# Self-attention in units of two heads, with scores and weighted values of several heads side by side on TensorE

### What does this kernel compute?

```python
x = x + xattn(_layernorm(x), ctx_2048, ...)
x = x + attn(_layernorm(x), Wq, bq, Wk, bk, Wv, bv, Wo, bo)      # B=2, S=256, E=512, H=16 heads of D=32
x = x + ffn(_layernorm(x), ...)

def attn(x, Wq, bq, Wk, bk, Wv, bv, Wo, bo):
    q, k, v = (proj(W, b) for each)                              # (x @ W.T + b) -> B, H, S, D
    scores = einsum('bhqd,bhkd->bhqk', q, k) / sqrt(D)
    scores = where(causal, -inf, scores) + alibi_bias(S)
    probs = softmax(scores)
    out = einsum('bhqk,bhkd->bhqd', probs, v)
    return out @ Wo.T + bo
```

### What does the change do?

A unit is now two heads (16 units). Scores of the two heads are issued in pairs on different row groups of TensorE, and the values of four heads (two units) column group beside column group. GpSimd multiplies the probabilities by the reciprocal sums, with a broadcast operand; VectorE computes only the reciprocals. The copies of the transposed probabilities go to VectorE in two of three units and to ScalarE in the third. Probabilities have three buffers, their transposes four; stages of up to five units are in flight. `s.p` and `s.s` move to other places in memory. The PSUM banks are 0 to 2 for scores, 3 to 6 for transposes and 7 for values.

```diff
@@ -511,10 +511,15 @@
     max_done, exp_done, probs_ready, pT_in_psum = sem("sa_max_done"), sem("sa_exp_done"), sem("sa_probs_ready"), sem("sa_pT_in_psum")
     pT_ready, av_done, oT_ready, out_in_psum = sem("sa_pT_ready"), sem("sa_av_done"), sem("sa_oT_ready"), sem("sa_out_in_psum")
     vec_step, pool_step, out_read = sem("sa_vec_step"), sem("sa_pool_step"), sem("sa_out_read")
+    recip_ready, pT_by_act = sem("sa_recip_ready"), sem("sa_pT_by_act")
     slopes = alibi_slopes()
     HC = P // AD
-    units = [(b, h) for b in range(B) for h in range(AH)]
+    units = [(b, hp) for b in range(B) for hp in range(AH // 2)]
+    N = len(units)
     W = S + P
+    on_act = lambda n: n % 3 == 2
+    by_act = lambda n: sum(on_act(k) for k in range(n + 1))
+    valid = lambda n: 0 <= n < N
 
     with nc.Block(no_gpsimd_drain=True) as block:
 
@@ -528,6 +533,12 @@
             own = Steps(pool_step)
             pool.wait_ge(stats_ready, QT)
             inverse_root_pool(pool, m.rstd[:, :], m.mv[:, :, 1], 1.0, LN_EPS, QT, m, own).then_inc(rstd_ready, 1)
+            for n in range(N):
+                pool.wait_ge(recip_ready, n + 1)
+                for t, (at, w) in enumerate(((0, S), (S, P))):
+                    p = r.p[:, n % 3, :, at:at + w]
+                    last = pool.tensor_tensor(p, p, spread(r.recips[:, n % 2, 2 * t:2 * t + 2], 2, w), ALU.mult)
+                last.then_inc(probs_ready, 1)
 
         @block.vector
         def _(dve):
@@ -564,30 +575,36 @@
                 dve.wait_ge(scores_done, n + 1)
                 if n >= 2:
                     dve.wait_ge(exp_done, n - 1)
-                dve.scalar_tensor_tensor(r.s[:, n % 2, :], r.rel[:, :], -slopes[units[n][1]], ps[:, n % 2, 0:W],
-                                         ALU.mult, ALU.add).then_inc(biased_done, 1)
-                dve.wait_ge(biased_done, n + 1)
-                for t, cols in enumerate((slice(0, S), slice(S, W))):
-                    dve.tensor_reduce(r.negmax[:, n % 2, t:t + 1], r.s[:, n % 2, cols], AX.X, ALU.max, negate=True).then_inc(max_done, 1)
-
-            def normalise(n):
+                for e in range(2):
+                    dve.scalar_tensor_tensor(r.s[:, n % 2, e, :], r.rel[:, :], -slopes[2 * units[n][1] + e], ps[:, (2 * n + e) % 3, 0:W],
+                                             ALU.mult, ALU.add).then_inc(biased_done, 1)
+                dve.wait_ge(biased_done, 2 * n + 2)
+                dve.tensor_reduce(r.negmax[:, n % 2, 0:2], r.s[:, n % 2, :, 0:S], AX.X, ALU.max, negate=True)
+                dve.tensor_reduce(r.negmax[:, n % 2, 2:4], r.s[:, n % 2, :, S:W], AX.X, ALU.max, negate=True).then_inc(max_done, 1)
+
+            def invert_sums(n):
                 dve.wait_ge(exp_done, n + 1)
-                if n >= 1:
-                    dve.wait_ge(probs_ready, n)
-                own.mark(dve.reciprocal(r.recip[:, 0:2], r.sums[:, n % 2, :]))
-                own.wait(dve)
-                for t, cols in enumerate((slice(0, S), slice(S, W))):
-                    last = dve.tensor_scalar(r.p[:, n % 2, cols], r.p[:, n % 2, cols], r.recip[:, t:t + 1], None, ALU.mult)
-                last.then_inc(probs_ready, 1)
-
-            bias_and_max(0)
-            for n in range(len(units)):
-                if n + 1 < len(units):
-                    bias_and_max(n + 1)
-                normalise(n)
+                if n >= 2:
+                    dve.wait_ge(probs_ready, n - 1)
+                dve.reciprocal(r.recips[:, n % 2, :], r.sums[:, n % 2, :]).then_inc(recip_ready, 1)
+
+            def columns(n):
+                dve.wait_ge(pT_in_psum, n + 1)
+                if n >= 4:
+                    dve.wait_ge(av_done, n // 2 - 1)
+                bank = 3 + 2 * (n % 2)
+                dve.tensor_copy(r.pT[:, n % 4, :], ps[:, bank:bank + 2, :].rearrange("p a b -> p (a b)")[:, 0:2 * W]).then_inc(pT_ready, 1)
+
+            for n in range(N + 3):
+                if valid(n - 3) and not on_act(n - 3):
+                    columns(n - 3)
+                if valid(n):
+                    bias_and_max(n)
+                if valid(n - 1):
+                    invert_sums(n - 1)
             for i in range(QT):
                 dve.wait_ge(out_in_psum, i + 1)
-                dve.tensor_tensor(r.att[:, :], ps[:, 6 + i % 2, :], r.bo[:, :], ALU.add).then_inc(out_read, 1)
+                dve.tensor_tensor(r.att[:, :], ps[:, i % 2, :], r.bo[:, :], ALU.add).then_inc(out_read, 1)
                 dve.wait_ge(out_read, i + 1)
                 own.mark(dve.tensor_tensor(m.x[:, i, :], m.x[:, i, :], r.att[:, :], ALU.add))
                 own.wait(dve)
@@ -600,33 +617,37 @@
                 act.activation(r.kT[:, o, :], ps[:, o, :], ACT.Identity, bias=r.bk[:, o:o + 1]).then_inc(k_ready, 1)
 
             def exponent(n):
-                act.wait_ge(max_done, 2 * n + 2)
+                act.wait_ge(max_done, n + 1)
                 if n >= 2:
-                    act.wait_ge(pT_in_psum, n - 1)
+                    act.wait_ge(recip_ready, n - 1)
+                if n >= 3:
+                    act.wait_ge(pT_in_psum, n - 2)
                 for t, cols in enumerate((slice(0, S), slice(S, W))):
-                    last = act.activation(r.p[:, n % 2, cols], r.s[:, n % 2, cols], ACT.Exp,
-                                          bias=r.negmax[:, n % 2, t:t + 1], accum_out=r.sums[:, n % 2, t:t + 1])
+                    for e in range(2):
+                        k = 2 * t + e
+                        last = act.activation(r.p[:, n % 3, e, cols], r.s[:, n % 2, e, cols], ACT.Exp,
+                                              bias=r.negmax[:, n % 2, k:k + 1], accum_out=r.sums[:, n % 2, k:k + 1])
                 last.then_inc(exp_done, 1)
 
             def columns(n):
                 act.wait_ge(pT_in_psum, n + 1)
-                if n >= 2:
-                    act.wait_ge(av_done, n - 1)
-                act.activation(r.pT[:, n % 2, :], ps[:, 2 + n % 2, 0:W], ACT.Copy).then_inc(pT_ready, 1)
-
-            def store_heads(n):
-                b, h = units[n]
-                act.wait_ge(av_done, n + 1)
-                act.activation(r.oT[:, h // HC, b * S:(b + 1) * S], ps[:, 4 + (n // HC) % 2, 0:S], ACT.Copy).then_inc(oT_ready, 1)
-
-            exponent(0)
-            for n in range(len(units)):
-                if n + 1 < len(units):
-                    exponent(n + 1)
-                columns(n)
-                if n >= 1 and n % HC == 0:
-                    store_heads(n - 1)
-            store_heads(len(units) - 1)
+                if n >= 4:
+                    act.wait_ge(av_done, n // 2 - 1)
+                bank = 3 + 2 * (n % 2)
+                act.activation(r.pT[:, n % 4, :], ps[:, bank:bank + 2, :].rearrange("p a b -> p (a b)")[:, 0:2 * W], ACT.Copy).then_inc(pT_by_act, 1)
+
+            def store_heads(q):
+                b, c = units[2 * q][0], units[2 * q][1] // 2
+                act.wait_ge(av_done, q + 1)
+                act.activation(r.oT[:, c, b * S:(b + 1) * S], ps[:, 7, 0:S], ACT.Copy).then_inc(oT_ready, 1)
+
+            for n in range(N + 3):
+                if valid(n):
+                    exponent(n)
+                if valid(n - 2) and on_act(n - 2):
+                    columns(n - 2)
+                if n >= 4 and n % 2 == 0:
+                    store_heads(n // 2 - 2)
 
         @block.tensor
         def _(pe):
@@ -658,51 +679,63 @@
             pe.wait_ge(qv_ready, 2 * EC)
 
             def scores(n):
-                b, h = units[n]
-                rows, c = slice(AD * (h % HC), AD * (h % HC) + AD), h // HC
+                b, hp = units[n]
+                c = hp // 2
                 if n >= 2:
-                    pe.wait_ge(biased_done, n - 1)
-                pe.matmul(ps[:, n % 2, 0:S], r.qT[rows, c, b * S + P:b * S + 2 * P], r.kT[rows, c, b * S:(b + 1) * S], start=True, stop=True)
-                pe.matmul(ps[:, n % 2, S:W], r.qT[rows, c, b * S:b * S + P], r.kT[rows, c, b * S:b * S + P],
-                          start=True, stop=True).then_inc(scores_done, 1)
+                    pe.wait_ge(biased_done, 2 * n - 1)
+                elif n == 1:
+                    pe.wait_ge(biased_done, 1)
+                for q0, k1, at in ((P, S, 0), (0, P, S)):
+                    for e in range(2):
+                        rows = slice(AD * ((2 * hp + e) % HC), AD * ((2 * hp + e) % HC) + AD)
+                        last = pe.matmul(ps[:, (2 * n + e) % 3, at:at + k1], r.qT[rows, c, b * S + q0:b * S + q0 + P], r.kT[rows, c, b * S:b * S + k1],
+                                         start=True, stop=True)
+                last.then_inc(scores_done, 1)
 
             def transposes(n):
                 pe.wait_ge(probs_ready, n + 1)
                 if n >= 2:
-                    pe.wait_ge(pT_ready, n - 1)
-
-                for k, at in enumerate((S, 0, P)):
-                    last = pe.transpose(ps[:, 2 + n % 2, k * P:(k + 1) * P], r.p[:, n % 2, at:at + P], m.ident[:, :])
```

(65 more changed lines are left out.)

### What did one profiled run look like?

How to read it: one execution, slowest core, us unless ns; L and a number is a source line. 1 busy time by engine, 2 the same in 40 slices (tenths; PEclk the granted TensorE clock), 3 DMA queues, 4 the chain that set the end, 5 groups by cost and what they waited for, 6 DMA issues and landing times. The chain is left out here.

```text
span 1710.1 us, 36843 instructions
## 1 busy us (share of the span) xinstructions
PE 1588.0 (93%) x14882; PEld 917.5 (54%) x14882; DVE 1038.1 (61%) x1893; ACT 1052.1 (62%) x1651; POOL 675.7 (40%) x281
## 2 busy tenths in 40 slices
PE   4899999999999999999699997999999698999997
PEld 2455555555555555555345553444444577878775
DVE  5655555555555556555414435338850699988886
ACT  3688888888888888888403331128860455655553
POOL 0555555555555555555100000330000333568775
PEclk8999999999999999999995558999999699999999
DMA  3111111114111111110300002000010478989995
GB/s 123 56 46 45 45 45 45 45 45 167 44 45 45 45 45 44 45 44 20 135 26 1 1 1 98 0 1 1 1 50 0 179 271 289 327 310 312 310 312 160
DMA packets 35880, 163.30 MB, mean 95 GB/s; under 512 B 4480, under 2 KB 4864, under 8 KB 26368
## 3 DMA queue, kind: packets, MB, share of 16 engines
q1 hardware_dynamic: 26928, 105.63, 17.7%
q0 software_dynamic: 8784, 55.32, 10.6%
HBM read 151.49 MB, written 9.44 MB: 94 GB/s over the span
## 5 line engine op out<-in xcount | busy, mean ns | idle before, releaser
L359 POOL TENSOR_TENSOR krstd<-kvar,neg_half 128x16 f32<-128x16 f32 x128 | 417.8, 3264 | 392.9 <-DVE kvar L374 392.9
L338 ACT ACTIVATE probs<-ps 128x1024 f32<-128x1024 f32 x512 | 495.8, 1025 | 124.3 <-PE ps L467 124.3
L482 PE MATMUL ps<-probs,v 128*17 128x256 f32 x4096 | 245.7, 380 | 0.0
L441 PE MATMUL ps<-w_hi,ctx_hi 128*128 128x512 f16 x512 | 195.3, 381 | 5.3 <-DVE ctx_lo L365 2.8
L443 PE MATMUL ps<-w_hi,ctx_lo 128*128 128x512 f16 x512 | 194.0, 379 | 0.0
L442 PE MATMUL ps<-w_lo,ctx_hi 128*128 128x512 f16 x512 | 194.0, 379 | 0.0
L1347 PE MATMUL ps<-mo_blockT,mo_w_hi 128*128 128x128 f16 x992 | 170.9, 221 | 1.7 <-ACT mo_blockT L1115 1.1
L1348 PE MATMUL ps<-mo_blockT,mo_w_hi 128*128 128x128 f16 x992 | 170.9, 221 | 0.0
L1349 PE MATMUL ps<-mo_blockT,mo_w_lo 128*128 128x128 f16 x992 | 170.8, 221 | 0.0
L1175 DVE SCALAR_TENSOR_TENSOR mo_w_lo<-mo_w_raw,mo_w_hi 128x2048 f16<-128x2048 f32 x62 | 148.4, 2393 | 24.1 <-ACT mo_w_hi L1109 24.0
L482 PEld LDWEIGHTS ps<-probs,v 128*17 128x17 f32 x4096 | 107.1, 97 | 103.6 <-DVE v L385 25.1
(11 more groups left out here) (246 smaller groups left out, 2871.2 us busy)
## 6 DMA issues: line engine op xcount, KB each, us to landing
ctx_raw<-in_ctx SPq DMA_DIRECT2D x128, 256.0 KB, 2.6
mo_w_raw<-in_experts SPq DMA_DIRECT2D x16, 2048.0 KB, 8.8
mo_w_raw<-in_experts SPq DMA_DIRECT2D x16, 1024.0 KB, 8.2
ga_wq<-in_ffn_wq SPq DMA_DIRECT2D x1, 4096.0 KB, 16.1
ga_wo<-in_ffn_wo SPq DMA_DIRECT2D x1, 4096.0 KB, 12.4
wkv_raw<-in_xattn_wkv SPq DMA_DIRECT2D x1, 2048.0 KB, 11.5
out<-x SPq DMA_DIRECT2D x5, 256.0 KB, 7.2
x<-in_x SPq DMA_DIRECT2D x1, 1024.0 KB, 5.0
```

The lines of the kernel that those rows point to most:

```text
L338: act.activation(r.probs[:, (n % 2) * GROUPS + g, :], score_ps[g % 2].rearrange("p a b -> p (a b)"), ACT.Exp, scale=XD ** -0.5).then_inc(e ...
L359: pool.tensor_tensor(r.krstd[:, :], r.kvar[:, :], m.neg_half[:, 0:SH], ALU.pow).then_inc(krstd_done, 1)
L441: pe.matmul(kv_ps, x_hi, r.w_hi[:, at], start=c == 0, stop=False)
L482: last = pe.matmul(acc[g // 2][32 * k:32 * k + VW, (g % 2) * S:(g % 2 + 1) * S], r.v[:, n % VRING, g * GH + k, :], r.probs[:, (n % 2) * GR ...
```

### What were the times without the change?

| | |
|---|---|
| time, median of 3 runs (lowest to highest) | 1718.92 us (1717.38 to 1719.96) |
| profiled execution, its own time | 1711.92 us |
| span of its trace | 1710.1 us |
| mean granted TensorE clock | 0.941 |
| busy: PE, DVE, ACT, POOL | 93%, 61%, 62%, 40% |

### What was expected?

TensorE at the lower clock was taken to bound attention; sixteen units (55 to 65 us) plus about 10 for fill and drain replace 124 us, net 48 to 60 us less: 1666 us, range 1653 to 1684.

### Did it help?

Faster: a run takes 3.5% less time than it did.

The kernel after took 1658.3 us (median of 4 runs, 1654.53 to 1667.95), the kernel before 1719.44 us beside it (1717.38 to 1721.79): a ratio of 0.9653, 95% interval 0.9606 to 0.9699. The profiled execution took 1655.02 us, its span is 1653.2 us.

A forecast was written before the change was run, and what follows sets the result against it.

The forecast's parts named there:

- TensorE at the lower clock set the pace: Attention units before the change: TensorE busy 113.79 of 116 us at granted clock 0.50, 3.83 us a head.
- scores of two heads and values of four run at once: Attention units, lower clock: scores 1.5 us, six transposes 1.7, values 0.7, together 3.9 us per two heads instead of 7.65.
- GpSimd's latency into a loop over two units: Attention units: reciprocal, GpSimd, transposes, copy and bias form a loop of some 7.5 us over two units, 3.7 a unit.
- The size of a unit: Attention, two heads with waits between the limits: 4.0 us at the lower clock, 3.4 if denser work restores the full one.
- filling and draining the pipeline: Start and end of the attention units: the longer pipeline adds about 10 us to the sixteen units.
- the predicted 65 to 75 us: Whole attention stage: sixteen units at 55 to 65 us plus about 10 for filling and draining, instead of 124.
- The output projection: After the attention units: the first output tile may lose less to the lower clock, 1 to 2 us.
- The way in which it would have been slower: Normalisation: GpSimd's broadcast multiply at four times its row, 8 us a unit, 138 us in all, about 1733 us; slower 0.03.

### Why the prediction held, and where a step of it did not

**What bounded the kernel before.** The prediction said that TensorE at the lower clock set the pace, 3.83 us a head. That was right: in the 124.2 us of the attention units TensorE was busy for 120.2 us at a granted clock of 0.51.

**The main cause of the gain.** The change saved 61.1 us in the medians and 56.9 us between the profiled spans, 55.3 of them in the attention units; 48 to 60 were predicted. The prediction's reason was that scores of two heads and values of four run at once, so that TensorE has about half as much to do at that clock. That is the main cause of the measured time, and the traces show it: scores of two heads 1.59 us (one head took 1.58 before), values of four heads 1.4 to 1.6 us (one head 1.42), transposes 1.47 us a unit; 3.8 us of TensorE time for two heads instead of 7.66, where 3.9 was predicted. TensorE's busy time in the units fell from 120.2 to 53.9 us and the units from 124.2 to 68.9 us; the clock, 0.61 instead of 0.51, gave a smaller part. With all overlap taken out again, two heads took 7.4 us as long as the clock was low, but the kernel lost only 16.3 us (1674.64 us) and the units only 18.2 of the 55.3: the clock rose in place of the overlap. So the measured gain is made by overlap, but the rest of the change would have brought most of it through the clock. The deeper pipeline, the buffers and the split of the copies were not taken out one by one.

**What stood behind it.** The time that was there to be won was the time lost to the lower clock, and the prediction took that clock for granted in the kernel before. With the scores of the kernel before contracted over all 128 rows instead of 32, with the same matmuls, columns and waits and nothing overlapped or moved, the granted clock was 1.00, a head took 1.90 us, the units 65.4 us and the kernel 1654.94 us, a ratio of 0.9654 to before where the whole change has 0.9653. So there are two ways to the same time, less work at half the clock or the same work at the full one, and taking away the first brought some of the second: without any overlap the units of the changed kernel took 87.1 us and not 124, with the clock at 0.78, which came back within a run of six us of transposes and values; without overlap of the values alone the kernel took 1660.74 us instead of 1658.3, with the clock at 0.85; without overlap of the scores alone, where those runs take 2.9 us, it stayed at 0.56 and the kernel took 1682.1 us. Which of the two ways a kernel took cannot be said from the whole time; the time of the units times the granted clock, 63 us before, 42 after, 65 with 128-row scores, shows it. The Trainium skill (TensorE: Matmul & The Clock Gate, "What's actually happening") says that the gate follows how busy TensorE has recently been. By busy time alone this case does not agree: 97% busy at 0.51 with 32-row scores, 94% busy at 1.00 with 128-row scores. That the rows themselves decide is not shown: with them the values of the scores changed and one of three changes between 128-row, 32-row and 32-column matmuls a head fell away, and there is one such pair of kernels. Nor does the share of 32-row scores decide alone: without any overlap they were about as large a part of TensorE's work as before, and the clock was 0.78.

**The step that failed: what limits a unit besides TensorE.** The prediction put GpSimd's latency into a loop over two units, 3.7 us a unit, close to the other limits. GpSimd was never the limit in the steady units: it took 1.66 us a unit (1.9 predicted), was busy for 25.8 of the 68.9 us, and TensorE waited for it for only 3.4 us, all of them among the last four units. Putting its work back on VectorE gave 1658.53 us, no difference that can be told from the spread. The loop that did bind was another, of one unit: scores 1.59, transposes 1.47, VectorE's copy of those transposes 0.96, bias 0.5, 4.5 us in sum and 4.64 measured, because VectorE copies unit n - 3 before it adds the bias to unit n. With these two swapped the waits of 1.51 us went, TensorE's idle time in the units fell from 15.0 to 9.8 us, the units took 54.4 us (9.2 of the 14.5 us won are matmuls that ran at a higher clock), and the kernel 1651.14 us.

**The size of a unit.** 4.0 us at the lower clock and 3.4 at the full one were predicted. From the scores of unit 3 (907.30 us) to those of unit 14 (954.75 us) it was 4.31 us a unit, mostly at the lower clock. The estimate was 0.3 us short by that loop. Another 10 us were predicted for filling and draining the pipeline, and they hardly show: the start took 5.9 us for three units, where three steady ones take 12.9, and that made up for the 13.6 us from the last scores to the output projection. Sixteen times 4.31 is 69.0 us already, and 68.9 were measured. So the units lay in the predicted 65 to 75 us because one term was too small and the other too large, which is luck.

**The output projection.** 1 to 2 us less were expected there from a better clock, and did not come: its matmuls took 16.34 us against 15.99, at a clock of 0.87 against 0.89. The time was there to be had, since with 128-row scores and the clock at 1.00 they took 13.99 us. The last units of the changed kernel ended in waits, and the clock was low again at the start of the projection.

**The way in which it would have been slower**, GpSimd's multiply at four times its row, did not come: with a broadcast operand it took 1.04 us for 512 columns, less than the 1.27 us of the row that it was priced by.

### What carries over to other kernels?

When TensorE is nearly always busy and still at the lower granted clock, ask which matmuls use few rows of the array before counting its work as fixed: here the same matmuls in the same order took half the time once they used all 128. Compare stage time times granted clock between versions, or a change of the clock will pass for a change of the work, in either direction; and when a part of a change is taken out, look whether the clock made up for it. And in an in-order engine put the operation that releases the next round of the bottleneck (here the bias, for which the scores were ready) ahead of the one that waits for the end of this round.

### What did the hardware show that was not expected?

- The granted clock stayed at 0.50 for more than 110 us while TensorE was busy for 98% of them, with 32-row scores in about 40% of the time; with 128 rows in the same matmuls it was 1.00 throughout. The Trainium skill (TensorE: Matmul & The Clock Gate, "Why this matters for your kernels") has a single matmul over 32 rows take the same time as one over 128. At one clock this agrees (at the full clock the scores of two heads took 1.50 us with 32 rows on one row group, and 1.48 with 128 rows). In the flow of this kernel, where the clock differed, a head took 3.83 us with the one and 1.90 us with the other.
- More work did not cost more time: with the values of four heads on one column group the stage took 69.5 us instead of 68.9, at a clock of 0.85 instead of 0.61.
- The clock came back in the changed kernel within a run of transposes and values, 918.14 to 920.80 us, and was low again at 924.04 us, behind a wait of 1.51 us; then it stayed low, through three more runs of transposes and values and two more such waits, until it came back in the run from 951.70 to 954.75 us. Where it comes back differs from profile to profile: with the normalisation on VectorE and the same matmuls, the clock over the units was 0.70 instead of 0.61.
